# Graph layer with batch norm: the node pass rebuilt (b by a bf16 product, sums on VectorE, x loaded ahead)

**Profiler page.** One profiled execution on the slowest core, in us unless ns is written; L12 is line 12 of the kernel. 1 busy time (PEld: TensorE's weight loads), 2 busy tenths in 40 slices (PEclk: granted clock), 3 DMA queues, 4 the chain that ended last, 5 costly groups with the idle time before them and its releaser, 6 DMA issues.

```text
span 999.7 us, 14034 instructions
## 1 busy us (share of the span) xinstructions
PE 652.7 (65%) x2374; PEld 410.2 (41%) x2374; DVE 750.5 (75%) x1646; ACT 408.7 (41%) x919; POOL 485.4 (49%) x424
## 2 busy tenths in 40 slices
PE   0000472062070076887888888988599989999998
PEld 0000251051060065666666666766455543333332
DVE  6368887878878804988898988889477856777775
ACT  2000031042050054666666666666377723444444
POOL 5879127437330022656556555556555471444440
PEclk9999997576576596999998998899799999999999
DMA  4673028247251064666666666665488856888885
GB/s 179 192 196 105 0 85 242 83 127 231 63 163 47 0 219 152 225 214 213 211 229 200 212 229 208 210 214 185 140 258 276 264 184 222 275 269 277 275 269 195
DMA packets 94693, 188.34 MB, mean 188 GB/s; under 512 B 16586, under 2 KB 16792, under 8 KB 94286
## 3 DMA queue, kind: packets, MB, share of 16 engines
q1 hardware_dynamic: 69326, 129.97, 38.1%
q0 software_dynamic: 25344, 58.14, 21.0%
HBM read 129.12 MB, written 83.72 MB: 213 GB/s over the span
## 4 chain that ended last, share of the span: by engine, by line
PE 25%; issue 24%; DMA 22%; DVE 12%; DVEq 9%; POOL 4%; ACT 3%; SPq 2%; ACTq 0%; POOLq 0%
DMA ring<-sum,node_row 8%; DMA ring<-in_x 7%; DVE arena L973 4%; POOL arena L423 3%; DMA ring<-z_d,cols_i 3%; DVE arena L962 3%; DVEq L970 3%; PE p_t L692 2%; PE p_sum L692 2%; DMA ring<-x_d 2%; DVEq L973 2%; DVE stat L1010 2%; PE p_t L664 2%; PE p_z L692 2%; PE p_sum L664 2%
## 5 line engine op out<-in xcount | busy, mean ns | idle before, releaser
L973 DVE SCALAR_TENSOR_TENSOR arena<-arena 128x320 f32 x256 | 145.0, 566 | 66.7 <-issue 45.0
L423 POOL DMA_INDIRECT ring<-sum,node_row x79 | 88.6, 1121 | 144.5 <-DMA ring<-in_x 120.3
L962 DVE TENSOR_TENSOR arena<-arena 128x320 f32 x260 | 131.5, 506 | 0.6
L612 PE MATMUL p_z<-W_hi,x_hi 128*128 128x512 f32 (+1 forms) x316 | 131.9, 417 | 0.0
L613 PE MATMUL p_z<-W_lo,x_hi 128*128 128x512 f32 (+1 forms) x316 | 131.4, 416 | 0.0
L423 POOL DMA_INDIRECT arena<-sum,node_row x79 | 78.7, 996 | 108.3 <-DVE arena L1125 90.4
L790 ACT ACTIVATE stdv<-mv,epsc 128x1 f32<-128x1 f32 (+1 forms) x158 | 46.4, 294 | 196.1 <-DVE mv L1014 196.1
L609 PE MATMUL p_z<-W_hi,x_lo 128*128 128x512 f32 (+1 forms) x316 | 96.2, 428 | 45.5 <-DVE x_lo L1033 45.0
L423 POOL DMA_INDIRECT ring<-in_x,cols_i x40 | 43.8, 1095 | 156.6 <-PE p_t L556 135.3
L487 POOL TENSOR_TENSOR acc<-acc,sq 128x512 f32<-128x512 f32 (+1 forms) x79 | 102.2, 1294 | 18.8 <-ACT sq L794 16.4
L1061 DVE SCALAR_TENSOR_TENSOR acc<-arena,noedge,acc 128x512 f32<-128x512 f32 (+1 forms) x79 | 95.1, 1203 | 11.4 <-DVE stat L1010 3.3
(11 more groups left out here) (176 smaller groups left out, 1478.6 us busy)
## 6 DMA issues: line engine op xcount, KB each, us to landing
ring<-in_x SPq DMA_DIRECT2D x78, 256.0 KB, 3.1
x_d<-ring SPq DMA_DIRECT2D x78, 256.0 KB, 2.9
z_d<-arena SPq DMA_DIRECT2D x78, 256.0 KB, 2.2
ring<-x_d SPq DMA_DIRECT2D x78, 256.0 KB, 3.4
sum<-ring SPq DMA_DIRECT2D x60, 256.0 KB, 3.9
out<-xT SPq DMA_DIRECT2D x26, 256.0 KB, 2.7
out<-WT SPq DMA_DIRECT2D x26, 256.0 KB, 2.7
out<-acc SPq DMA_DIRECT2D x26, 256.0 KB, 2.7
```

Source lines behind the costliest of these rows:

```text
L423: pool.indirect_dma_start(dest, None, table, bass.IndirectOffsetOnAxis(index[0:rows, at:at + 1], 0), **bounds).then_inc(done, 16)
L612: pe.matmul(p_z[k][0:rows, :], x1_hi[:, k, c, 0:rows], W_hi[:, c, :], start=False, stop=False)
L962: dve.tensor_tensor(to, to, prod[j % 4].rearrange("p (t s) -> p t s", s=EXT), ALU.add).then_inc(S["path_step"], 1)
L973: dve.scalar_tensor_tensor(prod[j % 4].rearrange("p (t s) -> p t s", s=EXT), part(x_src[k], at[3 * j]), coef[:, bass.ds(q * U + j, 1)], pa ...
```

**Timings so far.**

| what | us |
|---|---|
| median of three runs | 1001.48 (1000.96 to 1002.56) |
| the profiled execution's span | 999.7 |
| VectorE busy | 750.5 (75%) |
| TensorE busy | 652.7 (65%) |
| GpSimd busy | 485.4 (49%) |
| ScalarE busy | 408.7 (41%) |
| one mean shift on VectorE (L1023), 450 to 500 us | 0.443 |

**Reference program.**

```python
def L0(x, edge_attr, coeffs, src, dst, paths):      # 5000 edges, 10000 nodes, 512 wide
    x1 = x[src].reshape(-1, 16, 32); x2 = edge_attr.reshape(-1, 16, 32)
    contrib = coeffs[None, :, None] * x1[:, i1, :] * x2[:, i2, :]    # 64 paths
    edge_out = zeros.at[:, i3, :].add(contrib)
    return zeros.at[dst].add(edge_out)
def L1(x, src, dst, W, b, gamma, beta):
    agg = segment_sum(x[src], dst)
    h = relu(where(indeg > 0, agg, x) @ W.T + b)
    mean, var = h.mean(0), h.var(0)                  # over all nodes
    return (h - mean) * rsqrt(var + 1e-5) * gamma + beta
x = layernorm(x + L0(x, ...)); x = layernorm(x + L1(x, ...))
```

**Patch.** x is loaded eight tiles ahead into the place in SBUF where the tile's z will be kept (z's home), and the sums are gathered over it there. VectorE makes x1 from it into one of four ring slots. b, split into three bf16 parts, is added in PSUM by a product with three rows of ones, so that z has b in it. ScalarE takes the masked relu from PSUM and squares it; VectorE adds both to the running sums, and GpSimd adds nothing. In the edge pass z gathered by source has b in it once per edge, so a product of counts (how many rows beyond the first were added, from three equal flag columns) with b's parts corrects the sum; relu is then taken while masking and, in the output pass, while scaling.

```diff
+    M = 12
+    AHEAD = 8
...
-            for n in range(4):
-                store_sum(ET - 4 + n, n % 2)
-                sp.dma_start(ring[:, n, :], drows(x, n, P)).then_inc(x_loaded[n], 16)
+            sp.wait_ge(S["path_done"], 3 * GT)
+            for n in range(AHEAD):
+                sp.dma_start(zcols(n), drows(x, n, P)).then_inc(x_loaded[n], 16)
...
-                if exists(i, j + 5):
-                    n, slot, use, rows = tile(i, j + 5)
-                    if steady(i, n, X):
-                        sp.wait_ge(x1_stored[slot], 16 * use)
-                    if steady(i, n, 4):
-                        sp.dma_start(ring[0:rows, slot, :], drows(x, n, rows)).then_inc(x_loaded[slot], 16)
+                if exists(i, j + AHEAD):
+                    n, slot, use, rows = tile(i, j + AHEAD, M)
+                    if steady(i, n, AHEAD):
+                        sp.dma_start(zcols(n)[0:rows], drows(x, n, rows)).then_inc(x_loaded[slot], 16)
...
@@ GpSimd
-                    gather(ring[0:rows, slot, :], sum0, node_row, n, rows, x_patched[slot], ...)
-                pool.tensor_tensor(acc[0:rows, 1, :], acc[0:rows, 1, :], sq[0:rows, par, :],
-                                   ALU.add).then_inc(S["acc2_ready"], 1)
+                gather(zcols(n)[0:rows], sum0, node_row, n, rows, x_patched[slot], ...)
...
@@ TensorE, node pass
+                    pe.matmul(p_z[k][0:rows, :], ones3n[:, 0:rows], b3, start=True, stop=False)
                     pe.wait_ge(S["x1_lo_ready"], n + 1)
...
@@ TensorE, edge pass
+                pe.wait_ge(S["counts_ready"], t + 1)
+                for h in range(2):
+                    pe.matmul(p_edge(j, h), count3[j % 2], b3[:, halves[h]], start=True, stop=False)
...
+                pe.matmul(p_misc[0:3, 0:P], edge_flags, same_t, start=True, stop=True).then_inc(S["counts_psum"], 1)
...
@@ ScalarE, node pass: order now relu, z, x1_hi, square, root
-                    act.activation(ring[0:rows, slot, :], ring[0:rows, slot, :], ACT.Identity, scale=col(rstd, slot)[0:rows],
-                                   bias=col(nmr, slot)[0:rows]).then_inc(S["x1_ready"], 1)
+                    act.activation(hms[j % 2][0:rows, :], p_z[j % 2][0:rows, :], ACT.Relu, scale=col(noedge, n)[0:rows]
+                                   ).then_inc(S["hm_ready"], 1)
...
@@ ScalarE, edge pass
+                    act.copy(count3[(j + 1) % 2], p_misc[0:3, 0:P]).then_inc(S["counts_ready"], 1)
...
@@ VectorE, node pass
-                    dve.tensor_tensor(zcols(n)[0:rows], zcols(n)[0:rows], negb[0:rows], ALU.max).then_inc(S["h_ready"], 1)
+                    dve.tensor_scalar(ring[0:rows, slot % 4, :], zcols(n)[0:rows], col(mv, 2 * (slot % X))[0:rows],
+                                      col(rstd, slot % X)[0:rows], ALU.subtract, ALU.mult).then_inc(S["x1_ready"], 1)
...
+                    dve.tensor_tensor(acc[0:rows, 1, :], acc[0:rows, 1, :], sq[0:rows, j % 2, :],
+                                      ALU.add).then_inc(S["acc2_ready"], 1)
...
-                dve.scalar_tensor_tensor(acc[0:rows, 0, :], rows_in, mask, acc[0:rows, 0, :], ALU.mult,
-                                         ALU.add).then_inc(S["acc_ready"], 1)
+                dve.tensor_tensor(acc[0:rows, 0, :], acc[0:rows, 0, :], rows_in[0:rows, :], ALU.add
+                                  ).then_inc(S["acc_ready"], 1)
...
@@ VectorE, edge pass
+                    dve.tensor_scalar(hm[:], sum_rows[(j - 1) % 4], col(last_c, t - 1), 0.0, ALU.mult, ALU.max
+                                      ).then_inc(S["hm_ready"], 1)
...
-                        last = dve.tensor_tensor(sum_rows[j % 4][:, halves[h]], p_edge(j, h), negb[:, halves[h]], ALU.max)
+                        dve.tensor_copy(sum_rows[j % 4][:, halves[h]], p_edge(j, h)[:]).then_inc(S["rows_out"], 1)
...
@@ VectorE, output pass
-                    dve.tensor_tensor(zcols(n)[0:rows], zcols(n)[0:rows], p_misc[0:rows, :], ALU.mult).then_inc(S["scaled"], 1)
+                    dve.scalar_tensor_tensor(zcols(n)[0:rows], zcols(n)[0:rows], 0.0, p_misc[0:rows, :], ALU.max, ALU.mult
+                                             ).then_inc(S["scaled"], 1)
```

More of the change, by code:

```diff
@@ L124, in build @@
         WT = sb("WT", [P, KD, D], F32)
-        negb = sb("negb", [P, D], F32)
+        hm = sb("hm", [P, D], F32)
         acc = sb("acc", [P, 2, D], F32)
@@ L133, in build @@
         W_hi = nc.alloc_sbuf_tensor_at("W_hi", [P, KD, D], F32R, offset=WT_at)
+        hms = [ring[:, 4, :], ring[:, 5, :]]
         x1_hi = nc.alloc_sbuf_tensor_at("x1_hi", [P, 2, KD, P], F32R, offset=xT_at)
@@ L160, in build @@
         shift3 = WT[0:3, 1, P:P + D // 2].bitcast(BF16)
+        b3 = cols[0:3, 0:8, :].rearrange("p a t -> p (a t)")[:, 0:D // 2].bitcast(BF16)
+        ones3n = cols[0:3, 0:8, :].rearrange("p a t -> p (a t)")[:, D // 2:D // 2 + P // 2].bitcast(BF16)
+        last_c = cols[:, 8, :]
+        count3 = [WT[0:3, 0, k * (P // 2):(k + 1) * (P // 2)].bitcast(BF16) for k in range(2)]
         bn_rows = [sq[0:1, 0, :], sq[0:1, 1, :], WT[0:1, 2, :], WT[0:1, 3, :]]
@@ L166, in build @@
         rows_f = ring[0:ET, 0:3, 0:P + 1]
+        notfirst_rows = ring[0:ET, 0, 2 * P:3 * P]
         derived = ring[0:ET, 3:5, :].rearrange("t a (c p) -> t (a c) p", p=P)
@@ L222, in build, with node_steps @@
         out_stored = [sem(f"out_stored{k}") for k in range(X)]
-        def node_steps(eng, step, before, after, first=1):
-            for n in range(-before, first * X):
+        def node_steps(eng, step, before, after, m, first=1):
+            last = NFULL // m - 1
+            for n in range(-before, first * m):
                 step(0, n)
-            with eng.Fori(first, LAST_STEADY) as i:
-                for s in range(X):
+            with eng.Fori(first, last) as i:
+                for s in range(m):
                     step(i, s)
-            for n in range(LAST_STEADY * X, NT + after):
+            for n in range(last * m, NT + after):
                 step(0, n)
@@ L236, in exists, with tile @@
             return not isinstance(i, int) or 0 <= j < NT
-        def tile(i, j):
-            n = i * X + j
+        def tile(i, j, m):
+            n = i * m + j
             rows = NREST if isinstance(i, int) and n == NFULL else P
-            return n, j % X, i + j // X, rows
+            return n, j % m, i + j // m, rows
         def steady(i, n, least):
@@ L298, in store_sum @@
                 sp.dma_start(drows(sum0, t, P), ring[:, 4 + k, :]).then_inc(sum0_stored[k], 16)
-            with sp.Fori(0, ET // 2 - 2) as i:
+            with sp.Fori(0, 3 * GT // 2) as i:
                 for k in range(2):
                     store_sum(2 * i + k, k)
-            for n in range(4):
-                store_sum(ET - 4 + n, n % 2)
-                sp.dma_start(ring[:, n, :], drows(x, n, P)).then_inc(x_loaded[n], 16)
+            sp.wait_ge(S["path_done"], 3 * GT)
+            for n in range(AHEAD):
+                sp.dma_start(zcols(n), drows(x, n, P)).then_inc(x_loaded[n], 16)
+            with sp.Fori(3 * GT // 2, ET // 2) as i:
+                for k in range(2):
+                    store_sum(2 * i + k, k)
             for k in range(2):
@@ L347, in out_io @@
                 if exists(i, j + 4):
-                    n, slot, use, rows = tile(i, j + 4)
+                    n, slot, use, rows = tile(i, j + 4, X)
                     if steady(i, n, X):
@@ L352, in out_io @@
                 if exists(i, j):
-                    n, slot, use, rows = tile(i, j)
+                    n, slot, use, rows = tile(i, j, X)
                     sp.wait_ge(S["o_ready"], n + 1)
                     sp.dma_start(drows(out, n, rows), out_rows[slot][0:rows]).then_inc(out_stored[slot], 16)
-            node_steps(sp, out_io, 4, 2)
+            node_steps(sp, out_io, 4, 2, X)
             for slot in range(X):
@@ L471, in _ @@
                 pool.wait_ge(sum0_stored[k], 16 * (ET // 2))
[L473 to L486, removed]
-                pool.tensor_tensor(acc[0:rows, 1, :], acc[0:rows, 1, :], sq[0:rows, par, :],
-                                   ALU.add).then_inc(S["acc2_ready"], 1)
-            pool.wait_ge(S["acc_zeroed"], 2)
-            for n in range(-4, NT + 3):
-                node_rows(0, n)
+            for n in range(NT):
+                _, slot, use, rows = tile(0, n, M)
+                pool.wait_ge(x_loaded[slot], 16 * use + 16)
+                gather(zcols(n)[0:rows], sum0, node_row, n, rows, x_patched[slot],
+                       bounds_check=ET * P - 1, oob_is_err=False)
             for slot in range(X):
                 pool.wait_ge(z_stored[slot], 16 * len(range(slot, NT, X)))
-                pool.wait_ge(x1_stored[slot], 16 * len(range(slot, NT, X)))
+            for slot in range(4):
+                pool.wait_ge(x1_stored[slot], 16 * len(range(slot, NT, 4)))
+            pool.wait_ge(S["acc_ready"], NT)
+            pool.wait_ge(S["sq_ready"], NT)
             pool.wait_ge(S["xT_psum"], NT)
```

(100 more changed lines are left out.)

153 lines of the change are left out of this document (85 added, 68 removed).

**Estimate beforehand.** With the node pass's memory loop gone, TensorE was to bound it at 3.8 us a tile: 1001.5 - 24 (node pass) - 4 (entry, tail) + 9 (edge pass) + 3 (preparation) = 985.5 us; predicted 985, range 969 to 1000.

**After the run.** New time over old: 1.0334, so slower.

The changed kernel is slower: 1034.76 us median (1033.17 to 1036.01), against 1002.02 us for the kernel before on the same chip. The ratio is 1.0334, with a 95% interval of 1.0304 to 1.0365. The forecast was 985 us, 969 to 1000. The profiled execution took 1034.2 us, 34.5 us more than that of before.

A forecast was written before the change was run, and what follows sets the result against it.

The forecast's parts named there:

- The memory loop: Node pass: loading x eight tiles ahead ends the loop of x load and gathered sums, 11.93 us per three tiles.
- VectorE comes to 3.35 us a tile: Node pass: VectorE's work, 3.73 us a tile before, falls to some 3.35 us after passes are swapped.
- TensorE bounds the node pass at 3.74: Node pass: with b's product of 0.32 us TensorE bounds; 3.8 us a tile, 24 us off over 79 tiles.
- The edge pass costs 9 us more: Edge pass: products for b and counts add 16 us over 40 tiles, of which about 9 us come through.
- The hiding: Edge pass: about 7 of the 16 us added hide, since TensorE's first half there waits for gathers.
- A shorter entry and no tail of GpSimd's adds: Node pass: x already being there at entry and no GpSimd adds at the end take off 4 us.
- The strongest way to the other side: Whole kernel: node pass keeps 4.1 us a tile, edges and preparation pay 16 + 3 us; 1020 us; slower given 0.10.

**Why the prediction was wrong.**

The prediction gave 985 us (969 to 1000) and 85% to faster. It was wrong in direction. The main cause is the price of b on TensorE. Its products have three rows of weights (or three columns, for the counts) between products of 128 by 128, and cost far more than their length. With them and the copy of the counts left out of both passes, and everything else of the change kept, the kernel took 973.2 us, 0.970 of the kernel before, in place of 1034.8, or 1.033.

- *The memory loop (x loaded, sums gathered over it, three tiles every 11.93 us) ends.* Right. DMA fell from 22% to 5% of the chain of waits.
- *VectorE comes to 3.35 us a tile.* Right in direction and better in size: 38.02 us of 50 is 3.1 us a tile. The adds took 685 and 660 ns without GpSimd's beside them, x1 532.
- *TensorE bounds the node pass at 3.74, so 3.8 us a tile, 24 us off.* This step failed, and in two ways. The price for b was read from a product of the last pass as 0.32 us; it is 0.53 us, as the trace with the product left out of the node pass shows. The 0.32 us is the time from its start to the next start; the time for which it holds off its own start, behind full-size products, doesn't show in its own row. And the busy time of an engine was taken as the bound, where a loop through two engines was. x1 was put on VectorE behind the statistics, the transposes, b's product and the low products wait for it in that order, and the single buffer of x1's low part, which VectorE writes and the low products read, sends the end of this back to VectorE: 4.07 us, by chance the tile time of the kernel before. Moving the statistics behind x1, with no work changed, brought the tile to about 3.75 us and the kernel from 1.033 to 1.007 of before. Leaving b out of the node pass alone, with the list as it was, brought the tile to about 3.65 and the kernel to 0.991.
- *The edge pass costs 9 us more: 16 us of products for b and the counts, of which about 7 hide behind the waits for gathers.* This step failed most: it was 35.1 us. The term that was mis-sized is the price of the products, 0.40 us a tile; a tile went from 1.73 to 2.58 us in TensorE's chain, 0.47 for the new products' own length and 0.39 for the two places a tile where TensorE goes from full products to one with three rows or columns and back. Over 40 tiles that is 34 us in place of 16. With b and the counts out, the edge pass fell by 29.6 us; with the count product only moved beside b's, by 11.5. The hiding came about as said: in the kernel before, 36 tiles' squares span 68.3 us, 6.0 more than 36 times 1.73, where TensorE waited for gathers of z, and in the changed kernel it no longer waited for any. But the start of the stage took as much back: the first product of squares came 17.3 us into it, where it was 10.6. The granted clock was at its lower level there (1.2 GHz; 0.50 of full from 722 to 732 us and 0.55 from 732 to 742), where the kernel before had 0.82 and then full clock; in both TensorE had been all but idle ahead of it, busy for 1.83 and 0.02 us of the 10 from 712 to 722. Why the clock stayed low for longer was not tried.
- *A shorter entry and no tail of GpSimd's adds, 4 us off.* This step failed too, on a small term: the entry was 5.2 us longer. SyncE's eight loads of x are in its list ahead of the last ten stores of layer 0's sums, and are issued when these are due, at 352 us, since the store ahead of them waits that long. The last of the ten stores is issued at the end of the last row below, 356.31 + 22.54 = 378.9 us, where it was 372.2 us in the kernel before. This is read from the traces and wasn't tried by a run:

```profile
351.42 0.33 SPq L310 DMA_DIRECT2D sum<-ring  x1
351.96 4.00 SPq L318 DMA_DIRECT2D arena<-in_x  x8
356.31 22.54 SPq L310 DMA_DIRECT2D sum<-ring  x10
```

- *The strongest way to the other side: the node pass keeps 4.1 us because VectorE's longer in-order list is in front of x1, and the edge pass pays 16 us in full: 1020 us.* The mechanism was the right one for the node pass, and was given too little weight; for the edge pass the price was half of the measured.

What stays open: 5.5 us of the edge pass that remain without b and counts, which by the trace lie with VectorE's longer list there; the longer stretch at the lower clock; and why TensorE loads the weights of a three-row product, and those behind it, only when the product ahead is over, while it loads those of a padded one early.

**To carry to other kernels.**

A small product (few rows or columns of weights) between full ones costs what the full ones lose around it: measure it from the start of the product ahead to the start of the one behind, with and without it, and put small products side by side or pad them to full height. Padding a three-row product with zeros to 128 rows took its price from 0.53 to 0.22 us (tried in the node pass); putting two small ones side by side saved 0.19 us a tile (tried in the edge pass). When a wait on memory is taken away, follow one tile once around both engines' lists and back through each single buffer before trusting busy shares; what hands the next engine its work belongs ahead of work that nobody waits for.

**What was not expected of the hardware.**

- A product with three rows costs 0.31 us more than the same one with 128 rows, of which 125 are zero (0.53 against 0.22 us). The weights of the full one are loaded 0.11 us ahead of it, during the product before, and those of the small one only as it starts. With one row in float32r the tile was slower than with three in bf16, 1.040 against 1.033 of before.
- A VectorE pass over 128 x 512 float32 with two operands per row took 532 ns (x1), an add of two full operands 660 to 685 ns. In the kernel before a masked add took 1315 ns in the node pass, beside GpSimd's adds, and 752 ns in the edge pass, where GpSimd adds nothing.
- TensorE's busy time read 48.36 us of 50 in a stretch where the same work could be done in 8% less time (about 3.75 against 4.07 us a tile).
